# Linear attention of one token: head sums by matmul, products with an operand in PSUM, biases as matmul rows

**Profiler page.** The page is one execution under the profiler, slowest core; times in us unless marked ns, Lnnn a source line. Parts: engine busy times, 40 slices in busy tenths (PEclk is TensorE's granted clock), DMA queues, the critical chain, the costliest instruction groups (busy, mean ns, idle before and its releaser), DMA issues. The chain is left out here.

```text
span 5311.3 us, 62804 instructions
## 1 busy us (share of the span) xinstructions
PE 3334.4 (63%) x13327; PEld 1777.4 (33%) x13379; DVE 2924.1 (55%) x7433; ACT 1456.3 (27%) x3018; POOL 1406.5 (26%) x2673
## 2 busy tenths in 40 slices
PE   7644445454567869995784965984784961111567
PEld 5211111111333445553343642232342531000345
DVE  1698989989646421113553234745642128999432
ACT  2433333333323411111441113642341210000121
POOL 0477777777501000000211011000101014444000
PEclk9877767677778979997897987997896985555678
DMA  2000000000012110000313112101213000000000
GB/s 80 25 0 0 0 0 0 0 0 0 8 43 84 39 37 18 18 0 23 96 51 115 58 33 82 55 21 45 83 39 115 22 29 12 0 0 0 17 17 16
DMA packets 110442, 170.44 MB, mean 32 GB/s; under 512 B 16146, under 2 KB 81171, under 8 KB 109971
## 3 DMA queue, kind: packets, MB, share of 16 engines
q1 hardware_dynamic: 89410, 131.62, 8.2%
q10 hardware_dynamic: 17874, 29.40, 1.5%
q0 software_dynamic: 3072, 8.39, 0.5%
HBM read 127.43 MB, written 40.11 MB: 32 GB/s over the span
## 5 line engine op out<-in xcount | busy, mean ns | idle before, releaser
L1236 DVE TENSOR_REDUCE sm_MX<-sm_at 128x1 f32<-128x512 f32 (+3 forms) x784 | 488.3, 655 | 225.6 <-PE sm_at L1115 132.3
L559 PE MATMUL cell_kb<-KN,cell_sel 128*128 128x512 f32 x512 | 339.8, 753 | 369.3 <-ACT cell_sel L635 369.3
L665 POOL TENSOR_TENSOR cell_SQ<-cell_S,cell_QB 128x128 f32<-128x128 f32 x1024 | 507.5, 517 | 8.6 <-ACT cell_S L648 8.5
L673 POOL TENSOR_TENSOR cell_BS<-cell_S,BT 128x128 f32<-128x128 f32 x1024 | 413.5, 407 | 324.7 <-ACT cell_S L648 295.3
L648 ACT ACTIVATE cell_S<-cell_T 128x128 f32<-128x128 f32 x1024 | 313.4, 310 | 635.4 <-DVE cell_T L608 622.3
L563 PE MATMUL cell_qb<-QR,cell_sel 128*128 128x512 f32 x512 | 331.9, 735 | 243.7 <-ACT cell_QB L630 243.7
L1218 ACT ACTIVATE sm_EX<-sm_bt 128x1024 f32<-128x1024 f32 (+2 forms) x416 | 371.9, 922 | 268.1 <-PE sm_bt L1134 197.0
L1564 PE MATMUL ex_first<-XT,ex_w 128*128 x896 | 407.7, 599 | 24.9 <-DMA ex_w<-in_e_w 14.2
L1111 PE MATMUL sm_at<-sm_KS,sm_QS 96*128 96x512 bf16 (+3 forms) x1024 | 304.5, 348 | 128.2 <-DMA sm_KS<-split_k 99.1
L608 DVE TENSOR_TENSOR cell_T<-cell_BS,cell_T 128x128 f32<-128x128 f32 x1024 | 376.6, 409 | 0.2 <-issue 0.2
L863 POOL TENSOR_TENSOR hd_parts<-hd_R,hd_parts 128x512 bf16<-128x512 f32 x64 | 74.2, 1159 | 1097.4 <-ACT hd_parts L889 1097.4
(11 more groups left out here) (343 smaller groups left out, 5783.5 us busy)
## 6 DMA issues: line engine op xcount, KB each, us to landing
sp_w<-in_e_w ACTq DMA_DIRECT2D x28, 1024.0 KB, 8.9
split_q<-hd_parts SPq DMA_DIRECT2D x96, 128.0 KB
split_k<-hd_parts SPq DMA_DIRECT2D x96, 128.0 KB
sm_QS<-split_q SPq DMA_DIRECT2D x64, 192.0 KB
sm_KS<-split_k SPq DMA_DIRECT2D x64, 192.0 KB
ex_w<-in_e_w SPq DMA_DIRECT2D x12, 768.0 KB, 6.8
tok_xg<-in_xk SPq DMA_DIRECT2D x4, 2048.0 KB, 9.5
sm_QS<-split_q SPq DMA_DIRECT2D x64, 128.0 KB
```

Of the source, the lines that this page charges most:

```text
L559: pe.matmul(kb[pp % 4][:], sel[:], KN[:, 2 * pp:2 * pp + 2, :], start=True, stop=True).then_inc(kb_ready, 1)
L665: pool.tensor_tensor(SQ[:, t, c, :], S[t % 2][:, c, :], QB[(t // 2) % 2][:, t % 2, c, :], ALU.mult).then_inc(sq_done, 1)
L673: pool.tensor_tensor(h4(BS[:, c, :]), h4(S[(t + 1) % 2][:, c, :]), BT[:, c * CH:(c + 1) * CH, ds(TL * i + t, 1)].to_broadcast([P, CH, HD]) ...
L1236: dve.tensor_reduce(MX[hg % 2][:, qt, heads[0]:heads[-1] + 1], at[(NA * hg + i) % 2][:, 0:len(heads) * n] .rearrange("p (h k) -> p h k", k=n),
```

**Starting point.**

- time, median of 3 runs: 5315.17 us (5311.64 to 5316.34)
- span of the profiled execution: 5311.3 us
- busy over the span: TensorE, VectorE, ScalarE, GpSimd: 63%, 55%, 27%, 26%
- VectorE busy, slices 34 to 37 of 40 (132.8 us each): 8, 9, 9, 9 tenths
- TensorE busy in the same slices: 1 tenth
- GpSimd k*v product of the stage, 4352 elements: 20577 ns (mean)
- GpSimd sum of 128x512 in another stage: 1159 ns (mean)
- ScalarE copy of the transposed tile, 128x256 from PSUM: 384 ns (mean)

**Task.**

```python
B, N, C = x.shape            # 4, 512, 256
H = 16
D = C // H
xn = layer_norm(x, ln1_w, ln1_b)
q = (xn @ q_w.T + q_b).reshape(B, N, H, D).transpose(0, 2, 1, 3)
k = (xn @ k_w.T + k_b).reshape(B, N, H, D).transpose(0, 2, 1, 3)
v = (xn @ v_w.T + v_b).reshape(B, N, H, D).transpose(0, 2, 1, 3)
q = jax.nn.elu(q) + 1.0
k = jax.nn.elu(k) + 1.0
kv = jnp.einsum('bhnd,bhne->bnde', k, v)
qkv = jnp.einsum('bhnd,bnde->bhne', q, kv)
k_sum = k.sum(axis=1)
qk = jnp.einsum('bhnd,bnd->bhn', q, k_sum)
attn = qkv / qk[..., None]
attn = attn.transpose(0, 2, 1, 3).reshape(B, N, C)
attn = attn @ o_w.T + o_b
x = x + attn
```

**Modification.** The values get their column of ones from padded weights and a bias row (v plus ones is now 272 columns of a projection, left in PSUM and read there by VectorE). The biases are matmul rows against a row of ones. ScalarE makes relu(x), relu(-x) and exp(-relu(-x)), GpSimd adds them. VectorE makes both products of every tile; the sum over heads is 16 matmuls with the identity that accumulate in PSUM, from where the second product reads it. The loop over batches is written out over 16 tiles, with projection two tiles ahead and output one tile behind. XT is read by TensorE without a copy.

```diff
@@ buffers @@
+        wv1 = s.sb("wv1", [P, KC, AH, E1])
-        bqk = s.sb("bqk", [P, 2 * D])
+        ones = s.sb("ones", [1, P])
+        bqk = s.sb("bqk", [1, 2 * D])
+        bv1 = s.sb("bv1", [1, AH, E1])
+        bo = s.sb("bo", [1, D])
-        PR = [s.sb(f"PR{i}", [P, AD, E1, AH]) for i in range(2)]
+        PR = [s.sb(f"PR{i}", [P, AH, AD, E1]) for i in range(2)]
+        kv = [s.ps(f"kv{i}", [P, 512]) for i in range(2)]
+        tp = s.ps("tp", [P, KC, 2 * P])
+        yo = s.ps("yo", [P, 512])
+        v1 = lambda j: pv[j % 2][:, 0:AH * E1].rearrange("p (h e) -> p h e", h=AH)
...
@@ GpSimd @@
-                    for j in range(OWN, TB):
-                        pool.wait_ge(elu_ready, TB * b + j + 1)
-                        pool.wait_ge(v_ready, TB * b + j + 1 + TB)
-
-                        pool.wait_ge(kv_ready, TB * b + j + 1)
-                        pool.tensor_tensor(PR[j % 2][:], *keys_values(j), ALU.mult).then_inc(kv_product, 1)
+                pool.memset(ones[:], 1.0).then_inc(made, 1)
+                pool.memset(wv1[:], 0.0).then_inc(made, 1)
+                pool.memset(bv1[:], 1.0).then_inc(made, 1)
+                pool.wait_ge(made, 3)
+                pool.wait_ge(loaded, 16 * 7)
+                pool.tensor_copy(wv1[:, :, :, 0:AD], wv[:].rearrange("p c (h e) -> p c h e", h=AH)).then_inc(made, 1)
+                pool.tensor_copy(bv1[:, :, 0:AD], bv[:].rearrange("p (h e) -> p h e", h=AH)).then_inc(made, 1)
+                for j in range(NT):
+                    pool.wait_ge(ne_ready, j + 1)
+                    if j >= 2:
+                        pool.wait_ge(pq_ready, j - 1)
+                    pool.tensor_tensor(QK[j % 2][:], RE[j % 2][:], NE[j % 2][:], ALU.add).then_inc(elu_ready, 1)
@@ TensorE @@
+                def project(j):
+                    f = j % 2
+                    if j >= 2:
+                        pe.wait_ge(ne_ready, j - 1)
+                        pe.wait_ge(pr_ready, j - 1)
+                    x = slice(j * P, (j + 1) * P)
+                    pe.matmul(pqk[f][:], ones[:], bqk[:], start=True, stop=False)
+                    for k in range(KC):
+                        pe.matmul(pqk[f][:], XT[:, k, x], wqk[:, k, :], start=False, stop=(k == KC - 1))
+                    pe.matmul(pv[f][:, 0:AH * E1], ones[:], bv1[:].rearrange("p h e -> p (h e)"),
+                              start=True, stop=False)
+                    for k in range(KC):
+                        mm = pe.matmul(pv[f][:, 0:AH * E1], XT[:, k, x],
+                                       wv1[:, k, :, :].rearrange("p h e -> p (h e)"),
+                                       start=False, stop=(k == KC - 1))
+                    mm.then_inc(qkv_mm, 1)
+
+                def add_heads(j):
+                    pe.wait_ge(pr_ready, j + 1)
+                    if j >= 2:
+                        pe.wait_ge(pq_ready, j - 1)
+                    for h in range(AH):
+                        mm = pe.matmul(kv[j % 2][:, 0:N1], ident[:],
+                                       PR[j % 2][:, h, :, :].rearrange("p d e -> p (d e)"),
+                                       start=(h == 0), stop=(h == AH - 1))
+                    mm.then_inc(kv_mm, 1)
+
+                def output(j):
+                    pe.wait_ge(at_ready, j + 1)
+                    if j:
+                        pe.wait_ge(att_ready, j)
+                    for k in range(KC):
+                        mm = pe.transpose(tp[:, k, 0:P], AT[j % 2][:, k * P:(k + 1) * P], ident[:])
+                    mm.then_inc(turned, 1)
+                    if j:
+                        pe.wait_ge(y_ready, j)
+                    pe.matmul(yo[:, 0:D], ones[:], bo[:], start=True, stop=False)
+                    pe.wait_ge(att_ready, j + 1)
+                    for k in range(KC):
+                        mm = pe.matmul(yo[:, 0:D], ATT[j % 2][:, k, :], wo[:, k, :], start=False, stop=(k == KC - 1))
+                    mm.then_inc(o_mm, 1)
...
+                project(0)
+                project(1)
+                for j in range(NT):
+                    add_heads(j)
+                    if j + 2 < NT:
+                        project(j + 2)
+                    if j:
+                        output(j - 1)
+                output(NT - 1)
@@ ScalarE @@
+                def elu(j):
+                    f = j % 2
+                    act.wait_ge(qkv_mm, j + 1)
+                    if j >= 2:
+                        act.wait_ge(elu_ready, j - 1)
+                    act.activation(RE[f][:], pqk[f][:], ACT.Relu).then_inc(re_ready, 1)
+                    act.activation(NE[f][:], pqk[f][:], ACT.Relu, scale=-1.0).then_inc(re_ready, 1)
+                    act.wait_ge(re_ready, 2 * j + 2)
+                    act.activation(NE[f][:], NE[f][:], ACT.Exp, scale=-1.0).then_inc(ne_ready, 1)
+
+                def output(j):
+                    act.wait_ge(turned, j + 1)
+                    if j >= 2:
+                        act.wait_ge(o_mm, j - 1)
+                    act.activation(ATT[j % 2][:], tp[:, :, 0:P], ACT.Copy).then_inc(att_ready, 1)
+                    act.wait_ge(o_mm, j + 1)
+                    act.activation(Y[:, j, :], yo[:, 0:D], ACT.Copy).then_inc(y_ready, 1)
+
+                elu(0)
+                elu(1)
+                for j in range(NT):
+                    if j + 2 < NT:
+                        elu(j + 2)
+                    if j:
+                        output(j - 1)
+                output(NT - 1)
@@ VectorE @@
-                        dve.tensor_reduce(KV[:], PR[j % 2][:], AX.X, ALU.add).then_inc(kv_ready, 1)
+                def products(j):
+                    f = j % 2
+                    dve.wait_ge(elu_ready, j + 1)
+                    if j >= 2:
+                        dve.wait_ge(kv_mm, j - 1)
+                    k = QK[f][:, D:2 * D].rearrange("p (h d) -> p h d", h=AH)
+                    dve.tensor_tensor(PR[f][:], k.unsqueeze(3).to_broadcast([P, AH, AD, E1]),
+                                      v1(j).unsqueeze(2).to_broadcast([P, AH, AD, E1]), ALU.mult) \
+                        .then_inc(pr_ready, 1)
+
+                def weigh(j):
+                    f = j % 2
+                    dve.wait_ge(kv_mm, j + 1)
+                    q = QK[f][:, 0:D].rearrange("p (h d) -> p h d", h=AH)
+                    m = kv[f][:, 0:N1].rearrange("p (d e) -> p e d", d=AD)
+                    dve.tensor_tensor(PQ[:], q.unsqueeze(2).to_broadcast([P, AH, E1, AD]),
+                                      m.unsqueeze(1).to_broadcast([P, AH, E1, AD]), ALU.mult).then_inc(pq_ready, 1)
+                    dve.wait_ge(pq_ready, j + 1)
+                    c.inc(dve.tensor_reduce(QV[:], PQ[:], AX.X, ALU.add))
...
+                products(0)
+                for j in range(NT):
+                    if j + 1 < NT:
+                        products(j + 1)
+                    weigh(j)
```

More of the change, by code:

```diff
@@ L2282, in stage_linear @@
     E1 = AD + 1
-    OWN = 1
+    N1 = AD * E1
     with ExitStack() as stack:
@@ L2288, in stage_linear @@
         wv = s.sb("wv", [P, KC, D])
+        wv1 = s.sb("wv1", [P, KC, AH, E1])
         wo = s.sb("wo", [P, KC, D])
-        bqk = s.sb("bqk", [P, 2 * D])
[L2291 to L2297, removed]
-        PR = [s.sb(f"PR{i}", [P, AD, E1, AH]) for i in range(2)]
+        ones = s.sb("ones", [1, P])
+        bqk = s.sb("bqk", [1, 2 * D])
+        bv = s.sb("bv", [1, D])
+        bv1 = s.sb("bv1", [1, AH, E1])
+        bo = s.sb("bo", [1, D])
+        RE = [s.sb(f"RE{i}", [P, 2 * D]) for i in range(2)]
+        NE = [s.sb(f"NE{i}", [P, 2 * D]) for i in range(2)]
+        QK = [s.sb(f"QK{i}", [P, 2 * D]) for i in range(2)]
+        PR = [s.sb(f"PR{i}", [P, AH, AD, E1]) for i in range(2)]
         PQ = s.sb("PQ", [P, AH, E1, AD])
@@ L2305, in stage_linear @@
         pv = [s.ps(f"pv{i}", [P, 512]) for i in range(2)]
-        tp = [s.ps(f"tp{i}", [P, KC, 2 * P]) for i in range(2)]
-        yo = [s.ps(f"yo{i}", [P, 512]) for i in range(2)]
+        kv = [s.ps(f"kv{i}", [P, 512]) for i in range(2)]
+        tp = s.ps("tp", [P, KC, 2 * P])
+        yo = s.ps("yo", [P, 512])
         loaded = s.sem("loaded")
-        ones_ready = s.sem("ones_ready")
-        xs_ready = s.sem("xs_ready")
+        made = s.sem("made")
         qkv_mm = s.sem("qkv_mm")
[L2312 to L2315, removed]
+        re_ready = s.sem("re_ready")
+        ne_ready = s.sem("ne_ready")
         elu_ready = s.sem("elu_ready")
-        kv_product = s.sem("kv_product")
-        kv_ready = s.sem("kv_ready")
+        pr_ready = s.sem("pr_ready")
+        kv_mm = s.sem("kv_mm")
+        pq_ready = s.sem("pq_ready")
         chain = s.sem("chain")
@@ L2335, in _ @@
             def _(sp):
-                sp.dma_start(ident[:], ident_d).then_inc(loaded, 16)
                 for dst, src in ((wqk, wqk_d), (wv, wv_d), (wo, wo_d)):
@@ L2339, in _ @@
                 for dst, src in ((bqk, bqk_d), (bv, bv_d), (bo, bo_d)):
```

(45 more changed lines are left out.)

**Forecast.** TensorE's loop was to bound the stage: 8.7 + 4.5 + 2.1 + 0.5 + 1.1 + 0.2 = 17.1 us a tile, 274 us for sixteen, plus 20 and 2 us; stage 535 to 296 us, kernel 5080 us, range 5055 to 5125.

**Outcome.** New time over old: 0.9517, so faster.

The kernel takes 5057.68 us (median of 4 runs, 5056.17 to 5059.18) where the kernel before takes 5315.76 us (4 runs beside it). The ratio is 0.9517 with a 95% interval of 0.9503 to 0.953: 258 us less. The profiled executions have spans of 5311.3 and 5054.5 us, 256.8 us apart.

A forecast was written before the change was run, and what follows sets the result against it.

The forecast's parts named there:

- GpSimd's products hold VectorE up: Linear attention stage before the change: four small elu combinations take 18.09 us because a GpSimd product runs beside them.
- With one operand in PSUM: VectorE's two products per tile: about 1 ns an element, 4.7 us each, against 7497 ns with both operands in SBUF.
- milder rival: Product with a strided PSUM operand stays at 7.5 us; VectorE limits at about 20 us, kernel 5130 us; no separate chance.
- TensorE's loop sets the pitch: New linear attention stage: TensorE's work and waits, 17.1 us a tile, set the pace, against VectorE's 14.8 us.
- The head sum: Sum over heads on TensorE: sixteen matmuls of 272 columns, 8.7 us a tile at the upper clock.
- The output's part of the loop: TensorE's output work per tile, with its stand-still while ScalarE finishes elu passes and copies the turned tile: 3.9 us.
- The strongest way to a slower end: TensorE stays at its lower clock: tile about 33 us, stage 550 us, kernel 5330 us; chance of slower 0.02.
- about 296 us: Time of the whole linear attention stage after the change, down from 535 us.
- the ends and the preparation: First tile's way in and last tile's way out, some 20 us, plus preparing the padded weights, 2 us.
- the allowance for a low clock at the start: A few microseconds added to the kernel's forecast for a low clock at the start.

**Why the prediction was right.**

**What made the kernel faster.** The stage was bound by VectorE at 33.4 us a tile (133.8 us for a batch of four); after the change VectorE has 14.7 us of work a tile, and TensorE's loop sets a pitch of 17.0 us. The stage went from 540.3 to 283.3 us, which is the whole of the 256.8 us between the spans. The kernel went from 5315.76 to 5057.68 us; 5080 us were predicted, and the measured time lies 3 us above the lower end of the range (5055 to 5125). The runs divide the gain:
- GpSimd's share of the products: giving it to VectorE in the kernel before, and changing nothing else, gave 55 us (5259.48 us). VectorE operations of 0.42 and 0.62 us stood there until GpSimd's product ended, up to 10.9 us the one and 4.5 us on average the other.
- The step of 68 bytes with which the product with q read its SBUF operand: a step of one there gave 46 us more (5213.13 us).
- The head sum on TensorE instead of VectorE: putting it back on VectorE in the changed kernel cost 89 us (5147.02 us). It is a reduction of 4.7 us a tile, and a k*v product of 7.45 instead of 4.68 us.
- The rest, 5213.13 to 5147.02 us, 66 us, is the bias additions and elu off VectorE and the pipeline over all 16 tiles, the two together; no run took these apart. The traces of these two kernels give an estimate: operations of 43 us left VectorE, and its waits for other engines fell from 54 to 25 us.

**GpSimd's products hold VectorE up.** The prediction read this from four small elu combinations that took 18.09 us, and was right: with no GpSimd product beside them they take 2.48 us. It named these only; two divisions of each batch were held as well, 10.9 and 10.5 us for 0.42 us of work. A GpSimd that took 3 of 4 products was no help at all.

**"With one operand in PSUM" an element takes 1 ns.** Right in size, 4681 and 4687 ns for 4.7 us, and wrong in cause. The prediction took the 7.5 us for the price of two SBUF operands. The runs say otherwise: with both operands in SBUF a product takes 4692 ns (the kernel before, its head sum stored in another order) and 4684 ns (the changed kernel, v copied to SBUF), and with one operand in PSUM it takes 7.45 us when k is read 64 bytes apart in SBUF. What is slow is an innermost step of 64 or 68 bytes in SBUF; steps between that and one element were not tried. The changed kernel is fast because its k*v product reads v with a step of one and repeats k, and because the one operand still read 68 bytes apart, the head sum, lies in PSUM. That the prediction's rate came out was thus luck in part: for the k*v product it was the order of reading and not PSUM that gave it. A row of the kernel before could have told: an addition of 1024 elements, both operands in SBUF and read in order, takes 1226 ns, 1.2 ns an element with its start.

```profile
L255 DVE TENSOR_TENSOR rows_R<-H,Y 128x1024 f32 x1 | 1.2, 1226 | 2.9 <-ACTq L278 2.9
```

The Trainium skill has a mechanism that fits in "Advanced Engine Details and Errata", section "Memory Cachelines": SBUF has cachelines of 16 bytes, and an access pattern that goes to a different line each time pays. The trace agrees that it pays, 1.7 ns an element against 1.1; the size of the line no run here shows. The Trainium skill's "VectorE: DVE Perf Modes", section "The TRN2 errata", gives (N + 151) / 0.96 ns for an fp32 tensor_tensor addition of N elements; taken for a product of 4352 elements that is an estimate of 4691 ns. The runs have 4684 and 4692 ns with a step of one, and 7.5 us, which the formula does not give, with the large step.

The prediction's milder rival, a product with a strided PSUM operand at 7.5 us, did not occur (4687 ns), and it was priced too high: its 20 us a tile charge 7.5 us to both products, though only the one with q reads PSUM with a step. With that product alone at 7.57 us, as in the run with the PSUM operands copied to SBUF, a tile took 17.55 us and the kernel 5077.63 us, not 5130 us.

**TensorE's loop sets the pitch.** Right: 17.1 us predicted, 16.99 us measured, and VectorE waits 2.2 us a tile for it. Bringing the output ahead of the projection, which only takes a wait out of this loop, made the kernel 27.7 us faster. But that the sum came out is luck in part, because terms of it were off and cancelled. The head sum was put at 8.7 us at the upper clock; it takes 7.50 us there, 234 ns a record. It had been worked out from rows of four records, and a short row costs more a record: four records of the same 272 columns take 1.18 us, 295 ns each. And the clock was taken as steady: in twelve of thirteen tiles the granted clock fell behind the wait of 1.27 us from 2.4 to 1.2 GHz for some 3.4 us, which costs 1.7 us and makes the head sum up to 9.19 us long. With the output brought ahead and this wait gone, fourteen head sums in a row take 7.50 us. The output's part of the loop, put at 3.9 us with the stand-still for ScalarE, took 3.2 us. The strongest way to a slower end, a low clock through the whole stage, was thus met for a fifth of the time.

**The sum was 22 us too high.** The step that failed is the time of the new stage, "about 296 us": it measured 283.3 us. The prediction gave all 16 tiles the full pitch of 17.1 us and added 22 us for the ends and the preparation. But the first and the last tiles are shorter than the pitch: the starts of the product with q are 14.8, 14.7 and 16.6 us apart at the beginning, and 15.3 and 10.1 us at the end, where first the clock held through a head sum and then no projection stood between two head sums any more. From the first to the last start it is 241.3 us, 15 us less than 15 pitches of 17.1 us; the two ends together took 2 us more than they were given. That makes 13 of the 22 us. Of the others, 5 are the old stage, which was put at 535 us and measured 540.3 us, and 4 the allowance for a low clock at the start, which came on top.

**What to carry to other kernels.**

A VectorE product that runs slower than its neighbours is to be compared by its access pattern first: the same fp32 product took 7.5 us with an operand read 64 or 68 bytes apart in SBUF, and 4.7 us with a step of one or with an operand read 68 bytes apart in PSUM. The large step can also be moved to the written side of the operation ahead: a reduction that wrote 64 bytes apart stayed at 4.69 us. Handing large two-input work to GpSimd beside a VectorE with two-input operations is to be priced by what it holds up; here the help cost 55 us. In a loop that TensorE bounds, a wait of 1.3 us cost more than twice its length, with the clock (it and the 1.7 us of the slower head sum): in the other engine's queue, put the short operation that TensorE will wait for ahead of the long ones.

**What the runs showed of the hardware that was not expected.**

- An fp32 product of 4352 elements takes 7.45 to 7.57 us when an SBUF operand is read 64 or 68 bytes apart, and 4.68 to 4.69 us when it is not, with both operands in SBUF or one in PSUM. A PSUM operand 68 bytes apart, and a reduction's writes to SBUF 64 bytes apart, cost nothing (4687 ns each).
- In the changed kernel a wait of 1.27 us by TensorE was followed, 0.5 to 1.4 us after its end, by some 3.4 us at 1.2 GHz instead of 2.4 GHz, in twelve of thirteen repetitions. Without that wait the granted clock was 0.96 to 1.00 over stretches of 40 us, with two falls left, about 3 us after waits of 0.2 and 0.5 us. Why the thirteenth repetition kept its clock, and what brought these two falls, is open.
- A GpSimd product of 16.03 us takes 23.04 us when a VectorE product of 7.49 us with both operands in SBUF starts 0.11 us ahead of it.
